# Expert layers: the norm's turned tiles in two PSUM banks, the low-rank matmuls behind each tile

**Profiler page.** How to read it: one execution, slowest core, us unless ns; L and a number is a source line. 1 busy time by engine, 2 the same in 40 slices (tenths; PEclk the granted TensorE clock), 3 DMA queues, 4 the chain that set the end, 5 groups by cost and what they waited for, 6 DMA issues and landing times. The chain is left out here.

```text
span 1733.1 us, 28163 instructions
## 1 busy us (share of the span) xinstructions
PE 1537.1 (89%) x9624; PEld 1287.0 (74%) x9624; DVE 1065.6 (61%) x2135; ACT 865.8 (50%) x2808; POOL 691.5 (40%) x696
## 2 busy tenths in 40 slices
PE   5888777899898976877999789999999999999976
PEld 4666666778787865766777577888888888888855
DVE  6787856576868686466666545464645455554554
ACT  5666622576767673025454245364545545363531
POOL 2211040634444424044444266373736455564520
PEclk9999968999999996967999989999999999999996
DMA  3000011000000001014323011010101010101001
GB/s 132 13 14 7 1 43 31 25 19 2 26 1 7 2 1 43 1 49 116 109 73 109 2 61 37 25 36 24 38 23 61 0 61 9 52 12 48 1 13 49
DMA packets 18002, 59.60 MB, mean 34 GB/s; under 512 B 3072, under 2 KB 3328, under 8 KB 15616
## 3 DMA queue, kind: packets, MB, share of 16 engines
q1 hardware_dynamic: 17920, 58.52, 10.5%
HBM read 56.41 MB, written 2.10 MB: 34 GB/s over the span
## 5 line engine op out<-in xcount | busy, mean ns | idle before, releaser
L727 ACT ACTIVATE a_prob<-bank,a_minus_max 128x128 f32<-128x128 f32 x768 | 221.0, 380 | 64.2 <-DVE a_minus_max L839 62.9
L839 DVE TENSOR_REDUCE a_minus_max<-bank 128x4 f32<-128x512 f32 x192 | 130.5, 680 | 70.1 <-PE bank L49 70.1
L1784 ACT ACTIVATE a_prob<-a_prob,a_minus_max 128x128 f32<-128x128 f32 x256 | 99.8, 391 | 128.1 <-DVE a_minus_max L1854 128.1
L49 PE MATMUL bank<-a_wo_hi,a_oT_hi 128*128 128x512 f32 x320 | 135.8, 424 | 14.4 <-DVE a_oT_lo L1860 6.6
L855 DVE TENSOR_TENSOR a_pT_lo<-bank,a_pT_hi 128x512 f16<-128x512 f32 x192 | 131.3, 684 | 26.2 <-ACT a_pT_hi L723 25.6
L723 ACT CAST a_pT_hi<-bank 128x512 f16<-128x512 f32 x192 | 114.3, 595 | 42.5 <-PE bank L620 41.9
L49 PE MATMUL bank<-a_wo_hi,a_oT_lo 128*128 128x512 f32 x320 | 127.6, 399 | 0.0
L49 PE MATMUL bank<-a_wo_lo,a_oT_hi 128*128 128x512 f32 x320 | 127.4, 398 | 0.0
L620 PE MATMUL bank<-consts_sb,a_prob 128*128 128x128 f32 x768 | 116.5, 275 | 0.0
L620 PEld LDWEIGHTS bank<-consts_sb,a_prob 128*128 128x128 f32 x768 | 97.0, 142 | 26.3 <-issue 0.8
L1860 DVE TENSOR_TENSOR a_oT_lo<-bank,a_oT_hi 128x512 fp32r<-128x512 f32 x64 | 44.2, 691 | 105.3 <-ACT a_oT_hi L1790 105.3
(11 more groups left out here) (287 smaller groups left out, 4963.3 us busy)
## 6 DMA issues: line engine op xcount, KB each, us to landing
f_packed<-in_L_packed SPq DMA_DIRECT2D x11, 768.0 KB, 4.9
a_raw<-in_L_wq SPq DMA_DIRECT2D x8, 1024.0 KB, 4.9
a_raw<-in_L_wo SPq DMA_DIRECT2D x8, 1024.0 KB, 4.7
f_scales<-in_L_s SPq DMA_DIRECT2D x22, 256.0 KB, 5.6
a_raw<-in_L_wkv SPq DMA_DIRECT2D x8, 512.0 KB, 3.3
a_w_nat<-in_L_wqkv SPq DMA_DIRECT2D x4, 768.0 KB, 5.4
f_scales<-in_L_s SPq DMA_DIRECT2D x44, 64.0 KB, 4.7
x<-in_x SPq DMA_DIRECT2D x2, 1024.0 KB, 6.6
```

The source lines that it names most:

```text
L49: ins = nc.tensor.matmul(out, stationary[s], moving[m], start=first and n == 0, stop=last and n == 2)
L727: ins = nc.scalar.activation(prob[:, n % 4, h * P:(h + 1) * P], S[n % 2][:, h * P:(h + 1) * P], ACT.Exp, bias=minus_max[:, n % 4, h:h + 1])
L839: nc.vector.tensor_reduce(minus_max[:, n % 4, :], scores, AX.X, ALU.max, negate=True).then_inc(max_ready, 1)
L1784: ins = nc.scalar.activation(prob[:, n % 3, h, :], prob[:, n % 3, h, :], ACT.Exp, bias=minus_max[:, n % 3, h:h + 1], accum_out=sums[:, n % ...
```

**Starting point.**

| | before |
|---|---|
| time, median of 3 runs | 1719.79 us (1717.01, 1719.79, 1729.82) |
| span of the profiled execution | 1733.1 us, mean granted clock 0.944 |
| TensorE matmul busy | 1537.1 us (89%) |
| VectorE busy | 1065.6 us (61%) |
| ScalarE busy | 865.8 us (50%) |
| GpSimd busy | 691.5 us (40%) |
| expert layer 0, first to last work of VectorE | 226.16 to 288.61 us |
| expert layer 1, the same | 672.06 to 735.05 us |
| expert layer 3, the same | 1683.39 to 1723.60 us |

**Task.**

```python
x = x + ffn(_layernorm(x))

# layer 0, xf: 1024 x 512
logits = xf @ W_router.T                              # 8 experts
topk_p, topk_i = top_k(softmax(logits), 2)            # renormalised to 1
combine = sum(one_hot(topk_i) * topk_p[..., None], axis=1)
h = einsum('nd,erd->ner', xf, A_stack) * combine[..., None]     # rank 16
out = xf @ W_base.T + b_base + einsum('ner,eor->no', h, B_stack) * SCALING
# layer 1: a bias on the logits, sparsemax(logits) as the weights
# layer 3: the largest logit alone, no base product
```

**Patch.**

`NormTransposed` takes the number of its banks (four by default), and the turning of one tile becomes a function of its own. The expert layers give it two banks; `h` of two tiles shares a bank, and the weighted `h` is turned in pairs into the norm's banks. TensorE's order is written out anew, and the splitting of the base weights moves between the norm's tiles on ScalarE and VectorE.

```diff
     def turned(self, b):
-        return self.c.bank[b % 4][:, :].rearrange("p (k t) -> p k t", k=KC)
+        return self.c.bank[b % self.banks][:, :].rearrange("p (k t) -> p k t", k=KC)
...
+    def turn_on_tensor(self, pe, b):
+        pe.wait_ge(self.odd_ready if b % 2 else self.even_ready, b // 2 + 1)
+        if b >= self.banks:
+            pe.wait_ge(self.low, b - self.banks + 1)
+        for k in range(KC):
+            ins = self.nc.tensor.transpose(self.c.bank[b % self.banks][:, k * P:(k + 1) * P], self.ring[b % 3][:, k * P:(k + 1) * P],
+                                           self.c.ident)
+        ins.then_inc(self.full, 1)
...
-        norm = NormTransposed(nc, c, t + "norm_", ctx, xnT, [ring[:, i, :] for i in range(3)])
+        norm = NormTransposed(nc, c, t + "norm_", ctx, xnT, [ring[:, i, :] for i in range(3)], banks=2)
...
+        TURNED = c.bank[0:2]
+        def h_place(b):
+            first = 2 if base or b < W else 4
+            return c.bank[first + b % W // 2][:, (b % 2) * HALF // 2:(b % 2) * HALF // 2 + NA]
+        def out_bank(b):
+            return c.bank[4 + b % W] if base else c.bank[(6, 7, 2, 3)[b % W]]
+        def turned_hs(b):
+            return TURNED[b % W // 2][:, (b % 2) * P:(b % 2 + 1) * P]
...
+            def low_rank_in(b):
+                pe.wait_ge(norm.low, b + 1)
+                if b == 0:
+                    pe.wait_ge(ab_low, 1)
+                if base and b >= W:
+                    pe.wait_ge(hs_ready, (b - W) // 2 * 2 + 2)
...
+            def base_out(b):
+                if b == 0:
+                    pe.wait_ge(w0_low, 1)
+                if b >= W:
+                    pe.wait_ge(added, b - W + 1)
...
+            norm.turn_on_tensor(pe, 0)
+            for b in range(W):
+                norm.turn_on_tensor(pe, b + 1)
+                low_rank_in(b)
+            if base:
+                for b in range(W):
+                    if W + b + 1 < B:
+                        norm.turn_on_tensor(pe, W + b + 1)
+                    base_out(b)
+                turn_hs(0)
+                for b in range(W, B):
+                    low_rank_in(b)
+                for b in range(W):
+                    low_rank_out(b)
+                base_out(W)
+                base_out(W + 1)
+                turn_hs(1)
+                base_out(W + 2)
+                low_rank_out(W)
+                base_out(W + 3)
+                for b in range(W + 1, B):
+                    low_rank_out(b)
+            else:
+                for b in range(W, B):
+                    if b + 1 < B:
+                        norm.turn_on_tensor(pe, b + 1)
+                    low_rank_in(b)
+                turn_hs(0)
+                for b in range(W):
+                    low_rank_out(b)
+                turn_hs(1)
+                for b in range(W, B):
+                    low_rank_out(b)
...
-            norm.on_scalar(act)
-            if base:
+            def split_base():
                 act.wait_ge(w_loaded[2], 16)
                 nc.scalar.copy(parts[2][0], raws[2]).then_inc(w0_high, 1)
+            norm.on_scalar(act, split_base if base else None, at=2)
...
-                    dve.wait_ge(h_full, it * W + (u + 1))
+                    dve.wait_ge(h_full, it * W + u // 2 * 2 + 2)
...
-                for u in range(W):
-                    dve.wait_ge(hT_high, it * W + (u + 1))
-                    nc.vector.tensor_tensor(hT[1][:, u, :], c.bank[u][:, 0:P], fp(hT[0][:, u, :]), ALU.subtract).then_inc(hT_low, 1)
+                for u in range(0, W, 2):
+                    dve.wait_ge(hT_high, (it * W + u) // 2 + 1)
+                    nc.vector.tensor_tensor(hT[1][:, u:u + 2, :], TURNED[u // 2][:, 0:2 * P].rearrange("p (u t) -> p u t", u=2),
+                                            fp(hT[0][:, u:u + 2, :]), ALU.subtract).then_inc(hT_low, 1)
```

More of the change, by code:

```diff
@@ L63, with __init__ @@
 class NormTransposed:
-    def __init__(self, nc, c, t, ctx, xnT, ring):
+    def __init__(self, nc, c, t, ctx, xnT, ring, banks=4):
         def sb(name, shape):
             return ctx.enter_context(nc.sbuf_tensor(t + name, shape, F32))
-        self.nc, self.c, self.xnT, self.ring = nc, c, xnT, ring
+        self.nc, self.c, self.xnT, self.ring, self.banks = nc, c, xnT, ring, banks
         self.mv = sb("mv", [P, B, 2])
@@ L111, in shift_on_vector, with parts_on_vector @@
                                             ALU.mult, ALU.mult).then_inc(self.shift_ready, 1)
-    def parts_on_vector(self, dve, between=None):
+    def parts_on_vector(self, dve, between=None, at=1):
         nc = self.nc
@@ L129, in parts_on_vector, with on_scalar @@
                                     ALU.subtract).then_inc(self.low, 1)
-            if between and b == 1:
+            if between and b == at:
                 between()
-    def on_scalar(self, act, between=None):
+    def on_scalar(self, act, between=None, at=3):
         nc = self.nc
@@ L149, in on_scalar @@
             nc.scalar.copy(self.xnT[0][:, :, b * P:(b + 1) * P], self.turned(b)).then_inc(self.high, 1)
-            if between and b == 3:
+            if between and b == at:
                 between()
@@ L158, in on_gpsimd @@
             self.nc.gpsimd.tensor_tensor(self.rstd[:, part], self.var[:, part], self.c.minus_half[:, 0:HB], ALU.pow).then_inc(self.rstd_ready, 1)
+    def turn_on_tensor(self, pe, b):
[6 more added lines that the diff above has]
+        ins.then_inc(self.full, 1)
     def on_tensor(self, pe):
         for b in range(B):
[L162 to L168, removed]
+            self.turn_on_tensor(pe, b)
 def store_output(nc, c, d):
@@ L1024, in _ @@
         @block.tensor
         def _(pe):
-            norm.on_tensor(pe)
-            for it in range(B // W):
-                if it == 0:
+            def low_rank_in(b):
+                pe.wait_ge(norm.low, b + 1)
+                if b == 0:
                     pe.wait_ge(ab_low, 1)
-                for u in range(W):
[L1031 to L1038, removed]
-                if base:
-                    if it == 0:
-                        pe.wait_ge(w0_low, 1)
-                    for u in range(W):
[L1043 to L1052, removed]
-                    pe.wait_ge(ab_low, 2)
[L1054 to L1059, removed]
@@ new lines, in low_rank_in @@
+                if base and b >= W:
+                    pe.wait_ge(hs_ready, (b - W) // 2 * 2 + 2)
+                tok = slice(b * P, (b + 1) * P)
+                for k in range(KC):
+                    ins = split_passes(nc, h_place(b), [x[:, k, tok] for x in xnT], [x[:, k, :] for x in wa],
+                                       k == 0, k == KC - 1)
+                ins.then_inc(h_full, 1)
+            def base_out(b):
[3 more added lines that the diff above has]
+                    pe.wait_ge(added, b - W + 1)
+                tok = slice(b * P, (b + 1) * P)
+                for k in range(KC):
+                    split_passes(nc, out_bank(b)[:, :], [x[:, k, tok] for x in xnT], [x[:, k, :] for x in w0], k == 0, False)
@@ new lines, in turn_hs, with low_rank_out @@
+            def turn_hs(it):
+                for u in range(W):
+                    b = it * W + u
+                    pe.wait_ge(hs_ready, b + 1)
+                    if it == 0:
+                        pe.wait_ge(norm.low, B)
+                    elif u % 2 == 0:
+                        pe.wait_ge(hT_low, u // 2 + 1)
+                    nc.tensor.transpose(turned_hs(b), hs[:, u, :], c.ident).then_inc(hT_full, 1)
+            def low_rank_out(b):
+                if b == 0:
+                    pe.wait_ge(ab_low, 2)
+                if not base and b >= W:
+                    pe.wait_ge(added, b - W + 1)
+                pe.wait_ge(hT_low, b // 2 + 1)
+                split_passes(nc, out_bank(b)[:, :], [x[:, b % W, :] for x in hT], [x[:, :] for x in wb],
+                             not base, True).then_inc(out_full, 1)
@@ L1070, in _ @@
                     nc.scalar.activation(small[:, 1, :], small[:, 0, :], ACT.Exp).then_inc(exp_ready, 1)
-                for u in range(W):
-                    act.wait_ge(hT_full, it * W + (u + 1))
-                    nc.scalar.copy(hT[0][:, u, :], c.bank[u][:, 0:P]).then_inc(hT_high, 1)
+                for u in range(0, W, 2):
+                    act.wait_ge(hT_full, it * W + u + 2)
+                    nc.scalar.copy(hT[0][:, u:u + 2, :], TURNED[u // 2][:, 0:2 * P].rearrange("p (u t) -> p u t", u=2)).then_inc(hT_high, 1)
         @block.vector
@@ L1086, in _, with split_base @@
             norm.stats_on_vector(dve)
-            norm.parts_on_vector(dve)
-            if base:
+            def split_base():
                 dve.wait_ge(w0_high, 1)
                 nc.vector.tensor_tensor(parts[2][1], raws[2], fp(parts[2][0]), ALU.subtract).then_inc(w0_low, 1)
+            norm.parts_on_vector(dve, split_base if base else None, at=3)
             if layer == 1:
@@ L1096, in _ @@
                 for u in range(W):
```

(17 more changed lines are left out.)

**Outcome.** Run time went up by 0.76%.

The changed kernel takes 1734.56 us (median of 8 runs, 1729.88 to 1738.91); the kernel before, beside it, 1719.43 us (8 runs, 1717.01 to 1729.82). The ratio is 1.0076, 95% interval 1.0049 to 1.0103: slower by three quarters of a per cent.

The account below looks back on a forecast made before the run. Where the change acts, TensorE was taken to bound the kernel. Savings of 4.5 us in layer 0, 4.5 in layer 1 and 1 in layer 3 made 10 us, giving 1710 us, range 1700 to 1722 for 8 in 10.

Parts of the forecast that it names:

- the norm's gaps fill: Layer 3, without base matmuls: TensorE's idle gaps at the norm fill, but all eight low-rank inputs precede the first routing; 1 us off.
- both routing gaps: Layer 3: TensorE, busy for 1.15 of 3.60 us and 1.11 of 3.50 us there, was forecast to keep these idle stretches.
- 1.2 to 3.5 us from the earlier start: Layers 0 and 1: TensorE's unbroken stretch starts 5.8 us earlier with five more turned tiles inside; 1.2 us left, 3.5 at full clock.
- 3.5 us at the end: End of layers 0 and 1: base matmuls cover the wait for turned expert inputs, one tile's adds come earlier; 3.5 us gained.
- 1.5 us back for the second routing: Layers 0 and 1: the second routing comes behind the adds with less matmul work over it; some 1.5 us lost.
- The rival with 1729 us: Layers 0 and 1: half clock through 48 base matmuls each, some 9.6 us a layer, giving 1729 us; no separate chance given.

**Why the prediction was wrong.**

The forecast was 1710 us with a range of 1700 to 1722; measured were 1734.56 us, 13 us above the top. The sign was wrong.

**The main cause.** The change filled TensorE's gaps and lost its clock. In the changed kernel layer 3's low-rank matmuls and turned tiles keep TensorE busy for 20.29 of 20.30 us at a granted clock of 0.50; with twelve unread 512-column matmuls put right ahead of them the same work ran at 1.00 in 10.5 us. With that done in all three layers the kernel took 1721.56 us, 1.0004 times the time of the kernel before (0.9974 to 1.0034). The traces hold nine expert layers in the old order and eight in the new one without added matmuls. In six of the nine the clock was at 1.00 when the low-rank matmuls began or within a microsecond of that (layer 3 three times of three, layers 0 and 1 three times of six); in the new order it was at 0.50 in all eight, and stayed there until wider matmuls, of 512 columns, had run.

The Trainium skill (TensorE: Matmul & The Clock Gate, Part 1: The HAM clock gate) says that "the default state is throttled, and activity releases the throttle". The 20.29 of 20.30 us at 0.50 narrow that: these matmuls kept the engine busy by the profile and did not release it.

Step by step:

- *Layer 3, "the norm's gaps fill", 1 us off.* This is the step that failed worst: it took 47.5 us where it took 40.2 and 40.6 before, 7 us more. The gaps did fill, and the first routing even went behind the matmuls, though the forecast let both routing gaps stay. But the sum left the clock of the low-rank matmuls as the rows had it, while the change took apart what ran ahead of its rises: the run of turned tiles for the first four tiles, and the first half's outputs (512 columns) for the other four. Twelve of them, one tile, went from 1.4 us to 2.46 us; over eight tiles that is some 8.5 us, by estimate, more than the 7 us that the layer lost.
- *Layers 0 and 1, 4.5 us each: 1.2 to 3.5 us from the earlier start, 3.5 us at the end, 1.5 us back for the second routing.* Against an execution of the kernel before that ran its low-rank matmuls at half clock, layer 1 gained 3.9 us (62.99 to 59.08), near the forecast, and layer 0 gained 0.1 us (62.45 to 62.34). The start is about right: against the same execution, the turning of the first half's weighted `h` came 2.2 us sooner after the layer's start in layer 0 and 3.3 us in layer 1. The 1.5 us at the second routing measured as waits of 1.74 us in layer 0 and 0.83 us in layer 1, but in layer 0 the clock behind that wait was 0.50 for 3.4 us, which had no term. The end was mis-sized: the 7.24 us that it was read from were VectorE's wait, and TensorE, which bounds the layer, waited 0.35 us there (row below). VectorE finished 3.3 us behind TensorE's last matmul before and 2.7 us after, so the end gave 1 us in each layer and not 3.5.

```profile
282.24 0.50 PE L49 MATMUL bank<-f_wb_hi,f_hT_hi 128*128 128x512 f32 x1 [0.35 <-DVE f_hT_lo L1145]
```

- *The base itself.* The forecast set those gains against 1719.79 us, but read its rows from a trace that spans 1733.1 us. In a second trace of the same kernel, with these matmuls at 1.00, the two layers take 55.8 and 55.9 us, so the new order is 6.5 and 3.2 us slower than that. With the new order in these two layers alone the kernel took 1.0035 times the time before (1.0014 to 1.0056), with it in layer 3 alone 1.0055 times (1.0020 to 1.0089). The warning stood beside those rows: the span was longer than each timed run.
- *The rival with 1729 us: half clock through the first four base blocks of layers 0 and 1.* The right cause in the wrong place. In layer 0 the base product began at 244.84 us and the clock was 1.00 from 248.3 us, so about eight of its first 48 matmuls ran at half clock; the loss lies ahead of it, in the low-rank matmuls, and in layer 3, which has no base product.

What stays open: why the old order keeps the clock in layers 0 and 1 in some executions and not in others. In all six such layers traced it rose to 1.00 while the tiles were being turned. In three it was back at 0.50 when the low-rank matmuls began, having fallen at or just behind waits of 1.68, 1.43 and 1.41 us between the last tiles; in the other three it held, through waits of 1.42, 1.56 and 0.43 us ahead of the last tile. So the length of that wait does not separate them, and no run varied it. Nor is it isolated which part of the old order (four banks, or the tiles in a row) matters more: with all tiles turned first in two banks, layer 3 stayed at half clock and took 50.5 us, the kernel 1751.25 us.

**What to carry to other kernels.**

Price a filled gap at the clock that the filled stretch will have: look at what TensorE did just before each rise of the granted clock, and ask whether the change takes that apart. A stretch of narrow matmuls that starts at half clock can cost more than the idle time that it covers, so put wide matmuls, ideally useful ones, directly ahead of it. Price a wait on the engine that bounds the stretch: VectorE's 7.24 us here were TensorE's 0.35. And compare the span of the profile with the timed runs before adding up its rows; where it is longer than all of them, it shows an execution that they don't.

**What was not expected of the hardware.**

The same instructions hold either clock. In layer 3, low-rank matmuls (136 columns) and turned tiles ran from 1685.7 to 1711.0 us at 0.50 with TensorE full, and the first six tiles of them from 1683.2 to 1693.8 us at 1.00 in the kernel with the added matmuls: what came before decided, not the stretch itself. After the change TensorE ran 512-column matmuls ahead of each rise, for 3.4 us in layer 0 and 1.6 us in layer 1; in layer 3, with a clock of 0.50 through all that came before, it rose only when the low-rank outputs had run 3.5 us of them:

```profile
1712.50:1716.50 4.00, 4.00 (x10) 3.14 (x11) 1.67 (x4) 0.00 (x0) 0.00 (x0) 0.56 0.00 0
```

Narrow work can raise it too: in the first trace of the kernel before, layer 0 had run nothing but turned tiles (128 columns) from 228.93 us on when the clock rose at 234.0 us. The change mixed four transposes with twelve low-rank matmuls, and no such mix raised it in any trace.

A wait of 1.74 us (after the change) was followed by 0.50. So was one of 1.80 us, with eight such matmuls put ahead of layer 3's first turned tile, too early to help (1732.93 us); one of 1.56 us, in the second trace of the kernel before, was not.
